# Layer 0 of a two-layer graph network: the third node block of a group is summed right behind the second, ahead of dense steps 2 and 3

## The edit

While a group of 4 is gathered (groups 2 and up, except the two short ones at the end), window 2 now follows window 1 on every engine, and steps 2 and 3 follow each other. Window 2 of those groups is emptied right behind its products and no longer inside step 3. Group 1 keeps the old order.

```diff
@@ act_d4
-            if g < LAST and size(g + 1) > 2:
+            if g == 0:
                 act_empty(act, g + 1, 2)
@@ act_emptied1, and the same in evacuate1
-            if i != 2:
+            if g != 1 or i != 2:
                 act_empty(act, g, i)
@@ run_graph
             for i in range(GW):
                 steps[i](1, GW)
-                gather(2, i)
+                for k in ((0,), (1, 2), (), (3,))[i]:
+                    gather(2, k)
                 if i == 0:
                     steps[GW](0, 1)
             for g in range(3, LAST - 1):
                 for i in range(GW):
                     steps[i](g - 1, GW)
-                    gather(g, i)
+                    for k in ((0,), (1, 2), (), (3,))[i]:
+                        gather(g, k)
                     if i == 0:
                         steps[GW](g - 2, GW)
```

## The computation

```
x = x + L0_gnn(layernorm(x), relvectors, w_ih, w_hh, b_ih, b_hh, src, dst, edge_type)   # changed here
x = x + L0_ffn(layernorm(x), ...)                                                      # and here
x = x + L1_gnn(layernorm(x), ...)
x = x + L1_ffn(layernorm(x), ...)                                                      # 8 experts, top 2

def L0_gnn(h, ...):                       # 6250 nodes of 256, 100000 edges sorted by dst
    msg = h[src] + relvectors[edge_type]
    red = segment_sum(msg, dst, 6250)
    return gru_cell(red, h, w_ih, w_hh, b_ih, b_hh)
def L0_ffn(x, ...):                       # shared 3-layer MLP + 4 small experts, top 2, per node
    return shared_mlp(x) + sum(top2_weight * expert(x))
```

## The kernel as it stood

| what | value |
|---|---|
| time, median of 3 (lowest, highest) | 3496.32 us (3487.06, 3498.72) |
| profiled execution, its span | 3498.6 us, 3495.3 us |
| PE busy in the span | 2350.3 us (67%) |
| POOL busy in the span | 1851.8 us (53%) |
| PE busy in 600 to 700 us; 1000 to 1100; 1300 to 1400 | 92.05 us; 60.20; 40.75 |
| POOL busy in the same stretches | 55.69 us; 60.96; 61.00 |
| step 2 begins on PE in some groups of 4 | 237.31, 555.26, 717.53, 900.16, 1026.12 us |
| POOL, 100 to 1500 us, waits for a free ring slot (PE L825) | 108.6 us, 25 times, longest 13.3 |
| PE, 1000 to 1450 us, waits for gathered rows (POOLq L743) | 157.0 us, 41 times |

### Profiler output for the unedited kernel

How to read it: one execution, slowest core, us unless ns; L and a number is a source line. 1 busy time by engine, 2 the same in 40 slices (tenths; PEclk the granted TensorE clock), 3 DMA queues, 4 the chain that set the end, 5 groups by cost and what they waited for, 6 DMA issues and landing times. The chain is left out here.

```text
span 3495.3 us, 47188 instructions
## 1 busy us (share of the span) xinstructions
PE 2350.3 (67%) x11708; PEld 1594.5 (46%) x11709; DVE 1535.3 (44%) x4029; ACT 837.1 (24%) x1644; POOL 1851.8 (53%) x2046
## 2 busy tenths in 40 slices
PE   1488888988676663446666555544433799999991
PEld 1355555555334331224333232212111799999991
DVE  7455555555443241144545334223221455554545
ACT  2233333333221220111010000000000344454440
POOL 0354545556666666446666666666664344444440
PEclk6599999999777675567666666655655899999996
DMA  5222222223232332233333333333332222222116
GB/s 168 83 83 67 76 70 77 80 83 90 87 91 83 88 90 80 60 87 101 92 100 92 93 96 95 94 87 97 93 90 71 86 65 68 67 65 68 41 45 229
DMA packets 158063, 303.72 MB, mean 87 GB/s; under 512 B 47497, under 2 KB 91996, under 8 KB 157932
## 3 DMA queue, kind: packets, MB, share of 16 engines
q0 software_dynamic: 85984, 234.74, 22.8%
q1 hardware_dynamic: 40960, 36.11, 3.3%
q10 hardware_dynamic: 30988, 31.45, 2.7%
HBM read 261.78 MB, written 40.39 MB: 86 GB/s over the span
## 5 line engine op out<-in xcount | busy, mean ns | idle before, releaser
L755 POOL DMA_INDIRECT rows<-table,srcT x1568 | 1547.5, 987 | 964.8 <-issue 428.7
L821 PE MATMUL bank<-rows,onehot 128*128 x1952 | 673.5, 487 | 749.9 <-POOLq L743 689.6
L821 PEld LDWEIGHTS bank<-rows,onehot 128*128 x1952 | 218.1, 112 | 1165.1 <-issue 1037.1
L781 DVE SCALAR_TENSOR_TENSOR onehot<-iota_row,tbase,dstT 128x512 f16 x488 | 366.6, 754 | 627.0 <-PE bank L821 261.3
L1820 PE MATMUL bank<-xe_high,W_high 128*128 128x256 f32 x864 | 252.8, 293 | 30.2 <-DVE xe_low L1898 29.9
L1870 ACT ACTIVATE hid<-bank,b 128x256 f32<-128x256 f32 x432 | 181.7, 472 | 346.9 <-PE bank L1822 346.7
L1906 DVE TENSOR_TENSOR hid_low<-hid,hid_high 128x512 fp32r<-128x512 f32 x216 | 149.6, 693 | 233.9 <-ACT hid_high L1874 233.9
L1821 PE MATMUL bank<-xe_low,W_high 128*128 128x256 f32 x864 | 250.8, 290 | 0.0
L1822 PE MATMUL bank<-xe_high,W_low 128*128 128x256 f32 x864 | 250.3, 290 | 0.0
L1820 PE MATMUL bank<-W_high,hid_high 128*128 128x256 f32 x864 | 248.4, 287 | 0.0
L1822 PE MATMUL bank<-W_high,hid_low 128*128 128x256 f32 x864 | 244.0, 282 | 0.0
(11 more groups left out here) (344 smaller groups left out, 3731.3 us busy)
## 6 DMA issues: line engine op xcount, KB each, us to landing
rows<-table,srcT POOLq DMA_INDIRECT x1568, 2.7
W<-in_L_ffn_W_dram SPq DMA_DIRECT2D x14, 1024.0 KB, 6.7
y<-results ACTq DMA_DIRECT2D x12, 1024.0 KB, 9.4
x_res<-in_x_dram SPq DMA_DIRECT2D x1, 6144.0 KB, 22.9
out_dram<-x_res SPq DMA_DIRECT2D x12, 512.0 KB
table<-part ACTq DMA_DIRECT2D x11, 512.0 KB, 3.2
normal<-xn ACTq DMA_DIRECT2D x11, 512.0 KB, 3.5
table<-part SPq DMA_DIRECT2D x6, 512.0 KB, 2.9
```

Source lines behind the costliest of these rows:

```text
L755: nc.gpsimd.indirect_dma_start(out=rows[:, k % (M * U), 0:ROW], out_offset=None, in_=q.table, in_offset=bass.IndirectOffsetOnAxis(srcT[:, ...
L781: last = nc.vector.scalar_tensor_tensor(onehot[:, ds(slot, U), :], iota_row[:, :].unsqueeze(1).to_broadcast([P, U, P]), base, dstT[:, ds(k ...
L821: last = nc.tensor.matmul(acc[:, 0:ROW], hots[:, ds(hot0 + s * P, P)], ring_rows[:, ds(row0 + s * ROW, ROW)], start=False, stop=False, ski ...
```

## A guess before measuring

TensorE was taken to pace layer 0 until about 740 us, then GpSimd's gathers. Six groups at 5 us gave +30 us, less a 3.4 us ring wait about +26; the forecast was 3520 us, range 3500 to 3536.

## On the chip

Run time went up by 0.76%.

| kernel | median us (lowest, highest) | ratio to before, 95% interval |
|---|---|---|
| before | 3495.85 (3487.06, 3498.72) | |
| changed | 3520.83 (3514.46, 3531.18) | 1.0076 [1.0064, 1.0088] |

The change costs 25 us (0.8%). The profiled execution of the changed kernel has a span of 3519.6 us, against 3495.3.

A forecast was written before the change was run, and what follows sets the result against it.

The forecast's parts named there:

- The hole is not filled: TensorE's 3.47 us idle before step 2: window 2 cannot run there, its first one-hots coming only behind VectorE's layer norm.
- Only the groups paced by TensorE count: Layer 0: the change acts only through groups before GpSimd's last ring-full wait; later GpSimd's gathers set the pace.
- Window 2 in about 6 us at 1.53 us a block: Moved window 2: standing behind a wait, its four blocks take about 6 us until it closes, against 3.71 before.
- Step 2 at its old 23.5 us: Step 2 on TensorE: begins near 563.8 instead of 555.26, keeps its length of 23.5 us and ends at 587.3.
- 5 us per group: Each early group of layer 0: 4.8 us later at step 3 plus 0.6 us for ScalarE's copies, about 5 us.
- the longer wait for ScalarE's gates: Step 3: ScalarE's last copies of step 2 stand ahead of the gates' copy, an estimated 0.6 us more.
- Six groups, and slack behind them: Layer 0: six groups in the new order before the wait at 701.81 cost +30 us; behind it GpSimd has slack.
- The 3.4 us wait for a slot at window 2 of that group: GpSimd's ring wait at window 2: falls away because that window is consumed early, taking 3.4 us off the loss.
- +24 us forecast: Whole kernel: predicted 3520 us, slower (chance 0.72), though the terms were summed to about +26 us.
- The opposite: Before step 2: one-hots precede the layer norm's end, window 2 fills 3.47 us in six groups, about 3472 us; faster: chance 0.10.

## Looking back

### Why the prediction was right in its direction and sum, and where its terms were off

The main cause: VectorE executes in program order and has the layer norm of step 1 ahead of the one-hot matrices of window 2, the window that was moved forward, so that TensorE waits longer for that window (6.56 us, 567.02 to 573.58) than it had waited for the layer norm in front of step 2 (3.47 us). With window 2's one-hots left out, and all else of the new order kept, the kernel took 3499.56 us instead of 3520.83, a ratio of 1.0016 to the kernel before instead of 1.0076. It is not their place alone: with these one-hots built ahead of the layer norm, and window 1 emptied earlier by ScalarE, it still took 3518.03 us. In either order TensorE stands in front of window 2 until VectorE and ScalarE come to it, where in the kernel before it had step 2 to do while the one-hots were built.

The Trainium skill says in PSUM — Partial Sum Buffer, Engine vs sequencer instructions, that the queues of ScalarE, VectorE and GpSimd are strictly first in, first out. The trace agrees: the one-hots begin at 572.19 us, behind the layer norm's end at 570.57, though TensorE had used up those of window 1 by 567.02 and the trace shows no wait for a ring slot there.

- **The hole is not filled: right.** It was forecast that window 2 cannot run in TensorE's idle time in front of step 2, since its first one-hots come 6.0 us after window 1 closes (551.79 to 557.79 in the kernel before); they came after 6.06 us (567.02 to 573.08).
- **Only the groups paced by TensorE count: right.** With the old order in the seven early groups and the new one in the three later ones and in layer 1 (which shares the loop, and which the prediction had overlooked), the kernel took 3498.23 us, ratio 1.0009 [0.9997, 1.002].
- **Window 2 in about 6 us at 1.53 us a block: near in sum, off in its parts.** It was worked out for four blocks; the window has three there, and took 5.27 us (573.58 to 578.85): two ran at half clock, 1.88 and 1.91 us for four products where 1.03 is usual. Window 1's close and step 2's start came to lie 8.4 us further apart (12.03 us against 3.64), where 8.5 was forecast.
- **Step 2 at its old 23.5 us: wrong.** It took 20.4. Before, TensorE idled right ahead of step 2, and step 2 ran at a granted clock of 0.50 from its start at 555.26 until past 567 us. Now TensorE idles ahead of window 2, and the half clock falls on window 2 and on some 3.4 us in the middle of step 2 (0.50 from 585 to 587 us). Over seven groups step 2 gave back 13.3 us (157.8 to 144.5). With products of zeros in the wait the clock stayed at 1.00 in it, and window 2 took 7.4 us less over the seven groups.
- **5 us per group: off.** The group it was worked out for lost 2.1 us (from 81.2 to 83.3), the seven together 29.6, so 4.2 each, unevenly: the last one lost 8.3, of it 4.4 in the wait and window 2, where three blocks ran at half clock, and 3.7 in step 3, at a granted clock of 0.71. Step 3 in all grew by 9.1 us: 7 times 0.56 is the longer wait for ScalarE's gates (1.24 against 0.68), which had been forecast at 0.6, and 4.7 stand in the two groups in which part of step 3 ran at half clock (10.1 and 11.6 us against some 8.5).
- **Six groups, and slack behind them: wrong.** GpSimd's last long wait for a ring slot moved from 742.60 to 814.70 us, so the seventh group counts in full. The 3.4 us wait for a slot at window 2 of that group, which was to fall away, did so, but gave nothing: the one at its window 0 grew from 4.88 to 10.14 us, and two of 2.60 and 7.75 us stand behind it, at its window 3 and at the next group's window 0.
- **+24 us forecast, +25 measured.** The forecast's own sum was +26, two us above the time that it gave. The gathers of layer 0 end 30.2 us later, 1.0 us of which was there at the first. In the profiled pair 5 us came back where the order is not changed or GpSimd paces: 2.6 us between the last gather of layer 0 and the first of layer 1 (62.9 and 60.3), 2.4 us in layer 1's gathers (1168.5 and 1166.1). The four variants, whatever their order, took 59.3 to 60.3 and 1164.3 to 1170.7 us there, so what part of it is the change's stays open. The total was met by luck: the price of a group was too large (5 us against 4.2), the number of groups too small (six against seven), 3.4 us were taken off that did not come off, and the 5 us that came back had no term in the sum.

The opposite, that the one-hots could come ahead of the layer norm in effect, was tried in earnest: built there, with ScalarE's emptying moved as well, they gave 3518.03 us. TensorE's wait stayed ahead of window 2 at 4.8 us (563.99 to 568.80): VectorE first had to wait 1.64 us for a slot of the one-hots' ring, and ScalarE emptied window 1 only behind VectorE's next operation, up to 568.22.

### What to carry to other kernels

Before work is moved into an engine's idle time, follow its operands: if the engine that makes them is the one whose work causes the idle time, and its queue is in order, the moved work waits behind the same operation and longer (here 6.56 us instead of 3.47). Price a hole in TensorE with what runs behind it as well: here the work that stood first behind the hole ran at half clock, step 2 before the change and window 2 after it. And where a ring couples two engines, count the groups up to the last long ring-full wait of the changed schedule, not of the old one.

### What the runs showed of the hardware that was not expected

After 3.47 us of idle time in front of step 2, TensorE ran that step at a granted clock of 0.50 (1.2 GHz) until past 567 us, and it took 23.5 us; where it followed window 2 without a wait it took 20.4, and 18.7 in a group in which the clock was at 1.00 throughout. After the 6.56 us in front of window 2, in which TensorE ran but two short products, two blocks of four products took 1.88 and 1.91 us instead of 1.03, about 1.7 us more. With 18 further products of zeros in that wait the clock stayed at 1.00, and all of window 2's blocks in that group took 1.03 us; for the idle time in front of step 2 no run did the same. The Trainium skill has the rule in TensorE: Matmul & The Clock Gate, What's actually happening: "the default state is throttled, and activity releases the throttle." The trace agrees with it: the granted clock was 0.50 behind the wait, and 1.00 there with the zeros in it.
